# Attention pooling with LayerNorm: weights spread one tile sooner, maxima begun earlier, and a reordered tail

**Profile.** The page is one execution under the profiler, slowest core; times in us unless marked ns, Lnnn a source line. Parts: engine busy times, 40 slices in busy tenths (PEclk is TensorE's granted clock), DMA queues, the critical chain, the costliest instruction groups (busy, mean ns, idle before and its releaser), DMA issues.

```text
span 143.8 us, 5804 instructions
## 1 busy us (share of the span) xinstructions
PE 68.2 (47%) x1704; PEld 58.1 (40%) x1704; DVE 125.4 (87%) x1146; ACT 105.3 (73%) x666; POOL 116.8 (81%) x110
## 2 busy tenths in 40 slices
PE   3050005842458544419544446585443445859590
PEld 2020004631447444307444444574333334748570
DVE  1479998969999698899999898999999989999744
ACT  2375676986878488967878787979888787976470
POOL 7617669969999699699999999999999999999200
PEclk9999999999965899995999998579999996599999
DMA  4999999999999999999999999999999999930002
GB/s 105 427 431 424 430 419 435 420 424 420 435 423 413 426 418 430 418 423 427 424 421 427 418 427 431 424 424 431 424 431 420 435 413 413 404 123 3 0 5 73
DMA packets 6088, 52.89 MB, mean 368 GB/s; under 512 B 693, under 2 KB 1336, under 8 KB 2360
## 3 DMA queue, kind: packets, MB, share of 16 engines
q1 hardware_dynamic: 6016, 52.69, 88.0%
q10 hardware_dynamic: 56, 0.00, 0.0%
HBM read 52.43 MB, written 0.26 MB: 367 GB/s over the span
## 4 chain that ended last, share of the span: by engine, by line
DMA 42%; POOL 18%; ACT 11%; issue 10%; DVE 8%; PE 6%; SPq 2%; POOLq 0%; DVEq 0%; ACTq 0%
DMA x_slot<-r_padded_embeddings_dram 42%; POOL pool_prods L281 13%; ACT pool_prods L321 8%; PE partial_ps L428 6%; POOL weights L291 5%; DVE dve_prods L491 5%; SPq L225 2%; ACT probs L330 2%; ACT L390 1%; DVE result L550 1%; DVE scores L491 1%; ACT std L390 0%; DVE stats L533 0%; DVE scaled L540 0%; DVE rstd L545 0%
## 5 line engine op out<-in xcount | busy, mean ns | idle before, releaser
L491 DVE CUSTOM_DVE_ANT_0 dve_prods<-x_slot,vec_ps 128x128 f32<-128x128 f32 x515 | 113.8, 280 | 10.4 <-DMA x_slot<-r_padded_embeddings_dram 9.6
L321 ACT ACTIVATE pool_prods<-pool_prods 128x128 f32<-128x128 f32 x285 | 84.1, 297 | 27.6 <-POOL pool_prods L281 27.6
L281 POOL TENSOR_TENSOR pool_prods<-x_slot,w_rep 128x640 f32<-128x640 f32 (+2 forms) x63 | 88.3, 1423 | 16.3 <-DMA x_slot<-r_padded_embeddings_dram 16.0
L428 PE MATMUL partial_ps<-x_slot,weights 128*32 128x128 f32 x1600 | 63.1, 301 | 62.1 <-POOL weights L291 62.1
L428 PEld LDWEIGHTS partial_ps<-x_slot,weights 128*32 128x32 f32 x1600 | 52.7, 120 | 70.4 <-POOL weights L291 67.2
L321 ACT ACTIVATION_READ_ACCUMULATOR pool_prods<-pool_prods 128x1 f32 x285 | 53.5, 188 | 0.0
L491 DVE DVE_READ_ACCUMULATOR2_ANT scores<- 128x1 f32 x515 | 42.7, 83 | 0.0
L291 POOL TENSOR_TENSOR weights<-probs,sel 128x400 f32<-128x400 f32 x31 | 27.0, 870 | 1.6 <-ACT probs L330 1.5
L330 ACT ACTIVATE probs<-masked,neg_max 128x25 f32<-128x25 f32 x32 | 9.7, 303 | 0.2
L448 PE MATMUL raw_ps<-partial,fold 128*32 128x128 f32 x32 | 7.2, 311 | 2.3 <-ACT partial L345 2.3
L330 ACT ACTIVATION_READ_ACCUMULATOR probs<-masked,neg_max 128x1 f32 x32 | 6.0, 187 | 0.0
(11 more groups left out here) (45 smaller groups left out, 24.7 us busy)
## 6 DMA issues: line engine op xcount, KB each, us to landing
x_slot<-r_padded_embeddings_dram SPq DMA_DIRECT2D x29, 1600.0 KB, 13.7
x_slot<-r_padded_embeddings_dram SPq DMA_DIRECT2D x3, 512.0 KB, 6.0
x_slot<-r_padded_embeddings_dram SPq DMA_DIRECT2D x2, 576.0 KB, 8.2
x_slot<-r_padded_embeddings_dram SPq DMA_DIRECT2D x1, 832.0 KB, 13.4
x_slot<-r_padded_embeddings_dram SPq DMA_DIRECT2D x1, 768.0 KB, 11.7
x_slot<-r_padded_embeddings_dram SPq DMA_DIRECT2D x1, 320.0 KB, 12.5
x_slot<-r_padded_embeddings_dram SPq DMA_DIRECT2D x1, 192.0 KB, 12.5
out_dram<-result SPq DMA_DIRECT2D x1, 192.0 KB, 2.1
```

Source lines behind the costliest of these rows:

```text
L281: pool.tensor_tensor(pool_prods[:, i % 2, lo - POOL_FIRST:hi - POOL_FIRST, :], xs[i % SLOTS][:, lo:hi, :], w_rep[:, :].unsqueeze(1).to_bro ...
L321: done = act.activation(prods, prods, ACT.Copy, accum_out=scores[:, i % BUFS, j:j + 1])
L428: done = pe.matmul(into[PB * q:PB * (q + 1), 0:D], weights[:, b, j, :], xs[i % SLOTS][:, j, :], start=(m < GROUPS), stop=(m >= 2 * ROWS - ...
L491: done = dve.tensor_tensor_reduce(dve_prods[:, i % 2, n, :], xs[i % SLOTS][:, j, :], w_ps, 1.0, 0.0, ALU.mult, ALU.add, scores[:, i % BUFS ...
```

**Timings so far.**

- median of three runs: 145.5 us (145.37 to 145.86)
- the profiled execution's own time: 145.48 us
- its span in the trace: 143.8 us
- VectorE busy: 125.4 us (87%)
- GpSimd busy: 116.8 us (81%)
- ScalarE busy: 105.3 us (73%)
- TensorE busy: 68.2 us (47%)
- HBM read: 52.43 MB, 367 GB/s over the span

**Task.**

```python
scores = jnp.einsum('bld,d->bl', padded_embeddings, w_att) + b_att[0]   # (512, 200, 128), (128,)
mask = jnp.arange(L)[None, :] < lengths[:, None]
scores = jnp.where(mask, scores, -jnp.inf)
attn = jax.nn.softmax(scores, axis=-1)
pooled = jnp.einsum('bld,bl->bd', padded_embeddings, attn)
mu = jnp.mean(pooled, axis=-1, keepdims=True)
var = jnp.var(pooled, axis=-1, keepdims=True)
normed = (pooled - mu) * jax.lax.rsqrt(var + LN_EPS)
return normed * ln_gamma + ln_beta
```

**Change tried.** GpSimd spreads the weights of tile i-2, not i-3, after the products of tile i. VectorE's chain of maxima starts after 2 rows of a step, not 6. GpSimd's nine rows of a tile are rows 7 to 15, not 3 to 11. The loads of tiles 26 to 30 come in two parts (before, of tile 30 alone). ScalarE's copy of a pair's partial sums moves to the end of even steps, and at the end behind the last exponential. The first three rounds are centred, scaled, normalised and shifted by GpSimd at the end (before, by VectorE, partly in the loop), with one square root for the three, and ScalarE's queue stores them. The last spread reads its selector from PSUM, and the last round reads beta from PSUM.

```diff
+    LATE = 26
     LATE_LOADS = ((0, 12), (12, ROWS))
-    POOL_PARTS = ((3, 8), (8, 12))
-    LAST_POOL_PARTS = ((3, 9),)
+    POOL_PARTS = ((7, 12), (12, 16))
+    LAST_POOL_PARTS = ((3, 6), (6, 9))
...
     def is_late(g, i):
-        return isinstance(g, int) and tile(g, i) == LAST - 1
+        return tile(LAST_ROUND - 1 if not isinstance(g, int) else g, i) >= LATE
...
             def spread(g, i):
                 b, half = i % BUFS, i % 2
                 pool.wait_ge(probs_ready, tile(g, i) + 1)
-                if since(g, i, BUFS):
-                    pool.wait_ge(tiles_summed, tile(g, i) - BUFS + 1)
+                if since(g, i, BUFS - 1):
+                    pool.wait_ge(tiles_summed, tile(g, i) - BUFS + 2)
...
             def step(g, i):
                 multiply(g, i)
-                if since(g, i, 3) and not is_last(g, i):
-                    spread(g, i - 3)
-                if is_late(g, i) or is_last(g, i):
+                if since(g, i, 2) and not is_last(g, i):
                     spread(g, i - 2)
+                if isinstance(g, int) and tile(g, i) == LAST - 1:
+                    spread(g, i - 1)
 
             each_tile(pool, step)
             spread(LAST_ROUND, SLOTS - 2)
+            pool.wait_ge(raw_copied, LAST_ROUND)
+            pool.tensor_tensor(var_eps[:, :], moments_kept[:, done, 1], eps_z2[:, done], ALU.add).then_inc(var_eps_ready, 1)
+            pool.tensor_tensor(centred[:, :, :], raw[:, done, :], along(moments_kept[:, done, 0]),
+                               ALU.subtract).then_inc(centred_ready, 1)
...
+            pool.tensor_tensor(scaled[:, done, :], centred[:, :, :], across(gamma_rep), ALU.mult).then_inc(scaled_ready, 1)
...
+            pool.tensor_tensor(normed[:, :, :], scaled[:, done, :], along(rstd[:, done]), ALU.mult).then_inc(normed_ready, 1)
...
+            pool.tensor_tensor(result[:, done, :], normed[:, :, :], across(beta_rep), ALU.add).then_inc(result_ready, 1)
...
                     elif n == 0 and since(g, i, 2) and i % 2 == 0:
                         exponentials(g, i - 2, pair_of(g, i) - 1)
                         exponentials(g, i - 1, pair_of(g, i) - 1)
-                    elif n == 0 and since(g, i, 5) and i % 2 == 1:
-                        copy_partial(g, i - 5)
...
+                if since(g, i, 4) and i % 2 == 0:
+                    copy_partial(g, i - 4)
...
             each_tile(act, step)
-            copy_partial(LAST_ROUND, SLOTS - 6)
+            exponentials(LAST_ROUND, SLOTS - 1, LAST_PAIR + 1)
             copy_partial(LAST_ROUND, SLOTS - 4)
-            exponentials(LAST_ROUND, SLOTS - 1, LAST_PAIR + 1)
...
-            CHAIN_AT = 6
+            CHAIN_AT = 2
...
-                    dve.wait_ge(raw_copied, done + 1)
-                    centre(done, of_round(raw, done), gamma_ps)
```

More of the change, by code:

```diff
@@ L34, in attention_pool_layernorm @@
     LOADS = ((0, ROWS),)
+    LATE = 26
     LATE_LOADS = ((0, 12), (12, ROWS))
     LAST_LOADS = ((0, 9), (9, 17), (17, 22), (22, ROWS))
-    POOL_PARTS = ((3, 8), (8, 12))
-    LAST_POOL_PARTS = ((3, 9),)
-    POOL_FIRST, POOL_ROWS = 3, 9
+    POOL_PARTS = ((7, 12), (12, 16))
+    LAST_POOL_PARTS = ((3, 6), (6, 9))
+    POOL_ROWS = 9
     END_SPREADS = ((0, 5), (5, 14), (14, ROWS))
@@ L134, in attention_pool_layernorm @@
         mean_var = sb("mean_var", [P, 2])
-        var = sb("var", [P, ROUNDS])
+        moments_kept = sb("moments_kept", [P, ROUNDS, 2])
         eps_z2 = sb("eps_z2", [P, ROUNDS])
@@ L138, in attention_pool_layernorm @@
         rstd = sb("rstd", [P, ROUNDS])
+        var_eps = sb("var_eps", [P, LAST_ROUND])
+        centred = sb("centred", [P, LAST_ROUND, D])
+        normed = sb("normed", [P, LAST_ROUND, D])
         scaled = sb("scaled", [P, ROUNDS, D])
@@ L145, in attention_pool_layernorm @@
         vec_ps = psum("vec_ps", [P, 512])
-        w_ps, gamma_ps = vec_ps[:, 0:D], vec_ps[:, D:2 * D]
+        w_ps, sel_ps = vec_ps[:, 0:D], vec_ps[:, D:D + TB]
         penalty = psum("penalty", [P, 2 * 512])[:, :].rearrange("p (t j) -> p t j", t=TILES)[:, :, 0:ROWS]
@@ L163, in attention_pool_layernorm @@
         w_ps_ready = sem("w_ps_ready")
+        sel_ps_ready = sem("sel_ps_ready")
         w_rep_ready = sem("w_rep_ready")
@@ L169, in attention_pool_layernorm @@
         x_first_landed = [sem(f"x_first_landed{k}") for k in range(1, len(FIRST_LOADS))]
-        x_late_landed = [sem(f"x_late_landed{k}") for k in range(1, len(LATE_LOADS))]
+        x_rest_landed = [sem(f"x_rest_landed{s}") for s in range(SLOTS - 1)]
         x_end_landed = [sem(f"x_end_landed{k}") for k in range(1, len(LAST_LOADS))]
@@ L173, in attention_pool_layernorm @@
         penalty_ready = sem("penalty_ready")
-        gamma_ps_ready = sem("gamma_ps_ready")
         dve_scores = sem("dve_scores")
@@ L197, in attention_pool_layernorm @@
         rstd_ready = sem("rstd_ready")
-        var_ready = sem("var_ready")
+        moments_kept_ready = sem("moments_kept_ready")
+        var_eps_ready = sem("var_eps_ready")
+        centred_ready = sem("centred_ready")
+        normed_ready = sem("normed_ready")
         scaled_ready = sem("scaled_ready")
+        end_scaled_ready = sem("end_scaled_ready")
         result_ready = sem("result_ready")
+        end_result_ready = sem("end_result_ready")
         out_written = sem("out_written")
@@ L209, in landed_of @@
                 return x_landed[i % SLOTS]
-            return (x_first_landed if is_first(g, i) else x_late_landed if is_late(g, i) else x_end_landed)[k - 1]
+            return (x_first_landed[k - 1] if is_first(g, i) else x_end_landed[k - 1] if is_last(g, i) else
+                    x_rest_landed[i % SLOTS])
         def wait_landed(eng, g, i, k):
-            eng.wait_ge(landed_of(g, i, k), 16 * (g + i // SLOTS + 1) if k == 0 else 16)
+            if k == 0:
+                eng.wait_ge(landed_of(g, i, k), 16 * (g + i // SLOTS + 1))
+            elif isinstance(g, int):
+                eng.wait_ge(landed_of(g, i, k), 16)
+            else:
+                eng.wait_ge(landed_of(g, i, k), 16 * (g // (LAST_ROUND - 1) + 1))
         def of_round(buf, g):
@@ L223, in load @@
                 s = i % SLOTS
-                for k, (lo, hi) in enumerate(loads_of(g, i)):
+                for k, (lo, hi) in enumerate(loads_of(g, i) if isinstance(g, int) else LOADS):
                     sp.dma_start(xs[s][:, lo:hi, :].rearrange("p j d -> p (j d)"),
@@ L236, in _ @@
                 load(LAST_ROUND, i)
-            sp.wait_ge(result_ready, LAST_ROUND)
-            sp.dma_start(out_rounds[:, 0:LAST_ROUND, :], result[:, 0:LAST_ROUND, :]).then_inc(out_written, 16)
-            sp.wait_ge(result_ready, ROUNDS)
+            sp.wait_ge(end_result_ready, 1)
             sp.dma_start(out_rounds[:, LAST_ROUND, :], result[:, LAST_ROUND, :]).then_inc(out_written, 16)
@@ L280, in multiply @@
                         waited = k
-                    pool.tensor_tensor(pool_prods[:, i % 2, lo - POOL_FIRST:hi - POOL_FIRST, :],
+                    first = pool_parts_of(g, i)[0][0]
+                    pool.tensor_tensor(pool_prods[:, i % 2, lo - first:hi - first, :],
                                        xs[i % SLOTS][:, lo:hi, :],
@@ L300, in step, with along, across @@
                 multiply(g, i)
-                if since(g, i, 3) and not is_last(g, i):
-                    spread(g, i - 3)
-                if is_late(g, i) or is_last(g, i):
+                if since(g, i, 2) and not is_last(g, i):
                     spread(g, i - 2)
+                if isinstance(g, int) and tile(g, i) == LAST - 1:
+                    spread(g, i - 1)
             each_tile(pool, step)
             spread(LAST_ROUND, SLOTS - 2)
+            done = slice(0, LAST_ROUND)
+            def along(v):
+                return v.unsqueeze(2).to_broadcast([P, LAST_ROUND, D])
+            def across(v):
+                return v.unsqueeze(1).to_broadcast([P, LAST_ROUND, D])
+            pool.wait_ge(raw_copied, LAST_ROUND)
+            pool.tensor_tensor(var_eps[:, :], moments_kept[:, done, 1], eps_z2[:, done], ALU.add).then_inc(var_eps_ready, 1)
+            pool.tensor_tensor(centred[:, :, :], raw[:, done, :], along(moments_kept[:, done, 0]),
+                               ALU.subtract).then_inc(centred_ready, 1)
+            pool.wait_ge(centred_ready, 1)
+            pool.tensor_tensor(scaled[:, done, :], centred[:, :, :], across(gamma_rep), ALU.mult).then_inc(scaled_ready, 1)
+            pool.wait_ge(rstd_ready, 1)
+            pool.wait_ge(scaled_ready, 1)
+            pool.tensor_tensor(normed[:, :, :], scaled[:, done, :], along(rstd[:, done]), ALU.mult).then_inc(normed_ready, 1)
+            pool.wait_ge(normed_ready, 1)
+            pool.tensor_tensor(result[:, done, :], normed[:, :, :], across(beta_rep), ALU.add).then_inc(result_ready, 1)
         @block.scalar
@@ L319, in sum_row @@
             def sum_row(g, i, j):
-                prods = pool_prods[:, i % 2, j - POOL_FIRST, :]
```

(63 more changed lines are left out.)

**Predicted.** The prediction took the input stream to set the pace until about 126 us, with GpSimd, waiting for probabilities, falling behind it: 145.5 + 7 (lag) - 1 (tail) = 151.5 us, range 147.5 to 154.5.

**After the run.** The kernel now needs 1.4% more time.

The kernel after takes 147.58 us (median of four runs, 147.39 to 147.69) against 145.58 us in the same set of runs: ratio 1.0135, interval 1.0114 to 1.0156. It is 2.0 us slower: the direction was forecast, the size is a third of the forecast 6 us, and the time lies at the lower edge of the range. The profiled execution took 147.57 us, its span is 145.8 us.

The account below looks back on a forecast made before the run.

Parts of the forecast that it names:

- the direction: Whole kernel: slower, chance 0.85, against 0.12 for faster and 0.03 for the same.
- the forecast 6 us: Whole kernel: 7 us of GpSimd lag less 1 us won in the tail, on top of 145.5 us.
- The mechanism: Even steps: the spread waits for exponentials behind five product rows' sums, which wait for GpSimd's first part; about 0.95 us.
- fourteen pairs at 0.5 us make 7 us: Tiles 2 to 30: GpSimd's wait exceeds its slack by 0.5 us per pair, about 7 us the stream no longer hides.
- The excess per pair: GpSimd, each pair of tiles: a 0.95 us wait against 0.46 us of slack (7.22 against 7.68), 0.5 us over.
- The tail's 1 us: Tail: the last exponential stood behind a copy until 136.86, its maxima out at 135.87; up to 1.0 us back.
- VectorE's rows would partly bind: Tail: VectorE's rows then partly bind, limiting what the tail gives back; no size of its own.
- Its other remark: Tail: GpSimd has one spread less to do before the last products; no size of its own.
- The split loads: Late tiles: splitting their loads is worth nothing to an engine that is already behind.
- The other side: Whole kernel: stream hides the stall; the tail's 1 us and late tiles' 1.9 us give 142.6 us; faster had chance 0.12.

**Why the direction was right and the size wrong.**

**The main cause.** The kernel after is 2.0 us slower (147.58 us against 145.58) because GpSimd spreads the weights of tile i-2 in the step in which ScalarE only makes their probabilities. In every even step it stands 0.74 to 0.85 us for them, 12.3 us in all, and in the second half of the stream nothing hides this. With the spread three tiles back and ScalarE's copies back in odd steps, all else of the change kept, the kernel took 144.48 us: the place of the spread and of the copies costs 3.1 us, 2.3 us of which come back with the spread alone (145.25 us). Put alone into the kernel before, the moved spread made 150.79 us.

**The mechanism was read rightly.** The prediction said that ScalarE's exponentials stand behind the sums of five product rows, that these need GpSimd's first part, and that earlier maxima cannot change it. In the trace after, in the step of tile 22, GpSimd starts at 96.56, ScalarE sums from 98.13, the exponential starts at 99.61 although the maxima were out at 99.01, and the spread starts at 100.16. With the maxima begun after six rows again, GpSimd started tile 30's products at 128.46 instead of 128.45. The prediction also had GpSimd do its work in order, so that a spread that waits holds up the next tile's products: it idles 0.74 us at a spread (124.06) and then starts the next tile without waiting for a landing (124.89). "ScalarE/VectorE/GpSimdE queues are strict FIFO", says the Trainium skill, PSUM — Partial Sum Buffer, section Engine vs sequencer instructions. The trace agrees in that pair of rows.

**The step that failed: fourteen pairs at 0.5 us make 7 us.** The prediction let GpSimd fall behind the stream by 0.5 us in each of fourteen pairs of tiles. Both factors were too large; measured, it is eight pairs at 0.32 us, 2.6 us. That the time still lies inside the range, by 0.08 us, is no support for the sum.

- The number of pairs was the larger error. The stream's pace was read from four steps near the end, 3.84 us a tile or 7.68 a pair, and carried over the whole run. Up to tile 14 the landings let GpSimd start pairs only every 8.19 us ((64.67 - 15.52) / 6, before), and a pair with the wait takes it 7.97 us. Both kernels start tile 14 at 64.67. The proof is by runs: with the spread two tiles back only up to tile 13 the kernel took 145.26 us, as with the spread put back throughout and nothing else (145.25); with it two tiles back only from tile 14 on it took 147.74 us, as with it throughout (147.58).
- The excess per pair was reckoned as 7.22 + 0.95 - 7.68 = 0.5 us: GpSimd's own work in two steps and its wait, less the stream's pace. Measured, the eight pairs from tile 14 on take 7.92 to 8.01 us, 7.97 on average, against the stream's 7.65. An odd step lasts 3.57 us (85.05 to 88.62), not 2.74 + 0.87 = 3.61, since the next instruction starts a little before the row of the last one ends (87.80 + 0.87 = 88.67 against 88.62). The even step is longer by 7.97 - 2 x 3.57 = 0.83 us, not by 0.95: the spread starts 3.53 to 3.62 us after its step begins (64.67 to 68.27, 120.53 to 124.06), where the prediction, from one step of the kernel before, had the probabilities out after 129.53 - 125.86 = 3.67.

**The tail's 1 us.** The prediction took 1 us back in the tail, from the last exponential, which stood behind a copy. From tile 30 to the end the kernel won 0.6 us (17.94 to 17.35), not 1.0. The last exponential does follow its maxima at once; by how much that alone shortens the tail was not tried. But the wait for probabilities stands in the tail's first step too (0.79 us), and the early maxima bring VectorE late to its last mask, 137.65 instead of 137.07; with the maxima after six rows the kernel took 147.01 us. The prediction had said that VectorE's rows would partly bind there. Its other remark, that GpSimd has one spread less to do before the last products, does not hold: in the step of tile 30 both kernels spread two tiles (1.87 us from 128.60 before, 1.69 us from 132.04 after), and the spread that is saved stood behind those products. Which other part of the tail makes up the difference was not tried.

**The split loads.** The prediction said that they bring nothing to an engine that is behind. That fits the trace: after, tile 30 starts 2.6 us late in spite of them. With the spread and the copies put back GpSimd starts it at 124.76, 1.1 us sooner than in the kernel before, and from tile 26 on, the first with a split load, it no longer waits for a landing. No run took the split away alone, so that it is the cause is not shown.

**The other side.** The prediction's strongest way to a faster kernel, 142.6 us, assumed that the stream hides the wait. It does so in the first half, not in the second, and even with the wait gone the rest gave 1.0 us, not 2.9.

**A loss that the moved copies hide.** Alone in the kernel before, the moved spread costs 5.3 us; of the 5.0 us in the span (148.8 against 143.8) 2.7 are lost up to the start of tile 30 and 2.3 behind it. There GpSimd's last wait comes first, and then ScalarE stands 3.24 us for TensorE's sums between two copies, 2.02 in the kernel before. TensorE had stood 3.28 us for the first of these copies (1.90 before), and its granted clock was 0.50 from 138.8 to 141.8 us, the lower of its two levels, where the kernel before had 1.00. In the change the copies come earlier, the clock in the tail is 1.00, and this part is gone; what lowered the clock was not tried. 150.79 us is near the 151.5 us that was forecast, but it is made of other terms.

**What to carry to other kernels.**

When an engine gets a wait in every period, compare its new period with the pace of whatever feeds it, stretch by stretch over the whole run: here a wait of 0.8 us a pair cost nothing that the times show where it fitted under the feed, and 0.32 us a pair where it did not. "Sometimes, kernels have multiple regimes, where the most-contended engine changes over time", says the Trainium skill, Perfetto Trace Analysis, section Optimization Strategy. It is so here: the landings set the pace to 64.67 us and, in the kernel after, GpSimd from there on. A consumer moved one step closer to its producer needs the producer's place within the step checked, and what else was timed to the old distance, as ScalarE's copies here, moves with it or makes a wait of its own.

**What the runs showed of the hardware.**

The pace of landings was not that of the bytes. The windows of the kernel before (us, busy time of each engine, granted clock of TensorE, DMA share, GB/s) are:

```profile
15.50:64.70 49.20, 21.20 (x534) 18.08 (x538) 44.45 (x418) 37.21 (x247) 42.48 (x36) 0.93 1.01 423
64.70:125.90 61.20, 33.49 (x848) 28.66 (x842) 59.11 (x558) 50.36 (x333) 57.85 (x49) 0.86 1.01 423
```

423 GB/s in both halves, yet a pair of tiles landed every 8.19 us in the first and every 7.65 us in the second. The difference lies for the most part in three tiles, 6, 10 and 13, for which GpSimd waited 1.15, 1.17 and 1.20 us, in place of 0.16 to 0.34 in the steps around them:

```profile
32.03 2.77 POOL L281 TENSOR_TENSOR pool_prods<-x_slot,w_rep 128x640 f32<-128x640 f32 x2 [1.15 <-DMA x_slot<-r_padded_embeddings_dram]
...
48.46 2.78 POOL L281 TENSOR_TENSOR pool_prods<-x_slot,w_rep 128x640 f32<-128x640 f32 x2 [1.17 <-DMA x_slot<-r_padded_embeddings_dram]
...
60.91 2.77 POOL L281 TENSOR_TENSOR pool_prods<-x_slot,w_rep 128x640 f32<-128x640 f32 x2 [1.20 <-DMA x_slot<-r_padded_embeddings_dram]
```

In the kernel after, tiles 6 and 10 start within 0.01 us of the same times (32.04 and 48.45). With the spread and the copies put back the third late tile is 14 (64.58, after a wait of 1.13 us), not 13. Why these tiles land late stays open. One candidate that no run tried is in the same trace: besides the input, the DMA engines move transfers of the kind "instruction", twelve of them from 15.5 to 64.7 us in the kernel before and none from 80 to 124. Four of the twelve, at 30, 43, 51 and 60 us, each take 6.7 to 7.3% of the 16 engines in one microsecond, about 1.1 us if it is one engine (an estimate from these shares). Against it, those at 43 and 51 us, and two more of that size at 71 and 79 us, are not followed by a late tile in the next step.
